# Low halves of the feed-forward's hidden blocks: which engine subtracts the odd ones

### Which function is being tuned?

```python
def _ffn(x, w1, b1, w2, b2):
    h = jax.nn.gelu(jnp.einsum('bnd,hd->bnh', x, w1) + b1)   # 256 -> 1024
    return jnp.einsum('bnh,dh->bnd', h, w2) + b2             # 1024 -> 256
```

### What was edited?

The subtractions for odd m leave GpSimd's list and enter VectorE's at the same entries. The semaphore, its counts, the buffers and ScalarE's work stay as they are.

```diff
@@ on_gpsimd
-                            elif stage in ("up0", "up1"):
-                                for m in range(lo, hi):
-                                    if m % 2 == 1:
-                                        pool.wait_ge(S[stage + "_out"], at(stage + "_out", k, m))
-                                        pool.tensor_tensor(hid_l[:, k % CH, m, :], full[:, plan_full[stage, k, m][0], :],
-                                                           hid_h[:, k % CH, m, :], ALU.subtract).then_inc(S[stage + "_lo_odd"], 1)
@@ on_vector
                                     if m % 2 == 0:
                                         dve.wait_ge(S[stage + "_out"], at(stage + "_out", t, m))
                                         split(kept(stage, t, m), hid_h[:, c, m, :], hid_l[:, c, m, :], stage + "_hi", stage + "_lo", t, m // 2)
+                                    else:
+                                        dve.wait_ge(S[stage + "_out"], at(stage + "_out", t, m))
+                                        dve.tensor_tensor(hid_l[:, c, m, :], kept(stage, t, m), hid_h[:, c, m, :], ALU.subtract
+                                                          ).then_inc(S[stage + "_lo_odd"], 1)
```

### What did one profiled run look like?

The page is one execution under the profiler, slowest core; times in us unless marked ns, Lnnn a source line. Parts: engine busy times, 40 slices in busy tenths (PEclk is TensorE's granted clock), DMA queues, the critical chain, the costliest instruction groups (busy, mean ns, idle before and its releaser), DMA issues. The chain is left out here.

```text
span 2484.0 us, 54694 instructions
## 1 busy us (share of the span) xinstructions
PE 2133.2 (86%) x20464; PEld 1451.7 (58%) x20464; DVE 1778.7 (72%) x3873; ACT 1383.1 (56%) x2556; POOL 968.4 (39%) x937
## 2 busy tenths in 40 slices
PE   2989799897998979989799897997987688999992
PEld 1656465565665656656566565665654466777871
DVE  3667858768587685876958769587695867666882
ACT  2555555555555555555555555555654555665650
POOL 4123332433334334333343343433324256334663
PEclk9999899898998989989899898998998799999995
DMA  4000000101001010010100101001000334335878
GB/s 144 18 21 27 34 27 21 39 27 46 27 21 39 27 46 27 21 40 26 46 26 21 40 27 42 31 21 40 7 21 32 116 95 124 107 109 165 255 220 235
DMA packets 77190, 152.43 MB, mean 61 GB/s; under 512 B 9420, under 2 KB 52728, under 8 KB 73480
## 3 DMA queue, kind: packets, MB, share of 16 engines
q1 hardware_dynamic: 61896, 107.83, 14.5%
q0 software_dynamic: 15040, 41.11, 4.6%
HBM read 88.39 MB, written 60.51 MB: 60 GB/s over the span
## 5 line engine op out<-in xcount | busy, mean ns | idle before, releaser
L328 PE MATMUL bank<-x_h,wah 128*128 128x384 f16 x1056 | 354.9, 336 | 1.0 <-DVE x_l L949 1.0
L329 PE MATMUL bank<-x_l,wah 128*128 128x384 f16 x1056 | 354.5, 336 | 0.0
L330 PE MATMUL bank<-x_h,wal 128*128 128x384 f16 x1056 | 353.9, 335 | 0.0
L603 POOL TENSOR_TENSOR hid_l<-full,hid_h 128x384 f16<-128x384 f32 x192 | 180.4, 940 | 357.8 <-ACT hid_h L846 357.8
L328 PE MATMUL bank<-hid_h,wah 128*128 128x384 f16 x768 | 257.9, 336 | 19.3 <-issue 16.9
L329 PE MATMUL bank<-hid_l,wah 128*128 128x384 f16 x768 | 258.7, 337 | 0.0
L330 PE MATMUL bank<-hid_h,wal 128*128 128x384 f16 x768 | 257.9, 336 | 0.0
L844 ACT ACTIVATE full<-bank,col 128x384 f32<-128x384 f32 x384 | 218.4, 585 | 54.4 <-PE bank L330 52.5
L947 DVE CAST hid_h<-full 128x384 f16<-128x384 f32 x192 | 124.4, 648 | 167.3 <-ACT full L844 165.3
L1378 POOL DMA_INDIRECT chosen_rows<-ey,goes_to x156 | 154.9, 993 | 190.1 <-ACT ey L1489 158.4
L1613 DVE TENSOR_SCALAR clipped<-bank,job_b 128x256 f32<-128x256 f32 x312 | 136.2, 478 | 105.1 <-ACT eh_h L1480 103.7
(11 more groups left out here) (304 smaller groups left out, 6517.0 us busy)
## 6 DMA issues: line engine op xcount, KB each, us to landing
raw<-patches SPq DMA_DIRECT2D x24, 1152.0 KB, 5.1
xs<-sorted_rows SPq DMA_DIRECT2D x78, 258.0 KB, 2.9
yt<-chosen_rows SPq DMA_DIRECT2D x32, 576.0 KB, 5.3
residual_dram<-hin SPq DMA_DIRECT2D x24, 384.0 KB, 2.8
staged<-residual_dram SPq DMA_DIRECT2D x32, 288.0 KB, 6.7
out<-ob SPq DMA_DIRECT2D x16, 289.0 KB
staged<-layer_weights SPq DMA_DIRECT2D x6, 768.0 KB, 4.3
out<-ob SPq DMA_DIRECT2D x16, 288.0 KB, 7.0
```

Source lines behind the costliest of these rows:

```text
L328: pe.matmul(o, wh, xh, start=(k == 0), stop=False)
L329: pe.matmul(o, wh, xl, start=False, stop=False)
L330: mm = pe.matmul(o, wl, xh, start=False, stop=(k == len(terms) - 1))
L603: pool.tensor_tensor(hid_l[:, k % CH, m, :], full[:, plan_full[stage, k, m][0], :], hid_h[:, k % CH, m, :], ALU.subtract).then_inc(S[stage ...
```

### What were the times without the change?

| | before |
| --- | --- |
| median of 3 runs | 2483.8 us |
| the profiled execution, its span | 2485.72 us, 2484.0 us |
| TensorE (PE) busy | 2133.2 us, 86% |
| VectorE (DVE) busy | 1778.7 us, 72% |
| ScalarE (ACT) busy | 1383.1 us, 56% |
| GpSimd (POOL) busy | 968.4 us, 39% |
| of this, line 603, the odd low halves | 180.4 us, 192 of 940 ns |
| granted TensorE clock, mean | 0.934 of full speed |

### What was predicted before the run?

TensorE, busy 86% of the span, was taken to bound the kernel. A net delay of 0.5 us in each of 24 tiles, 12 us, about half reaching TensorE, added 6 us and gave 2489 us, range 2474 to 2506 us.

### Did it help?

The edit cost 0.54% of the run time.

The changed kernel takes 2496.9 us (median of 4 runs, 2496.54 to 2497.41) against 2482.8 us before (4 runs, 2481.02 to 2487.42): a ratio of 1.0054, with a 95% interval of 1.0037 to 1.0071. It is slower by 14 us. In the profiled executions the spans are 2494.8 and 2484.0 us.

The account below looks back on a forecast made before the run.

Parts of the forecast that it names:

- TensorE bounds the kernel, and what counts is what the change does to VectorE's list: TensorE, busy 86% of the span, waits longest for the half sum, 52.5 us, which often follows late VectorE work.
- VectorE gains about 35 us of busy time: On VectorE, 192 added subtractions cost 107 us, less faster casts and subtractions: net some 35 us, to about 1815 us.
- The casts were to give back 57 us: VectorE's 192 casts of hid_h, 652 ns beside GpSimd's work, were to fall to 353 ns, 57 us in all.
- The even subtractions: VectorE's 192 existing subtractions, 635 ns on average against 559 seen alone, were to give back 15 us.
- The odd low halves hardly hold TensorE, 2.5 us: TensorE's wait for GpSimd's odd low halves was taken as only 2.5 us in 1200 us.
- The delay shows behind the last odd block of a stretch, reaches the late residual add and the half sum, and costs half of 12 us: VectorE goes on 0.8 us later, less 0.3; net 0.5 us in 24 tiles, 12 us, about 6 us reaching TensorE.
- The sum takes every us of wait as a us of time: The forecast added about half of 12 us of VectorE delay, 6 us, directly to the kernel's time.
- A little slower, 2489 us, 2474 to 2506: Whole kernel: 2489 us; chances 0.42 slower by over 0.3%, 0.38 within 0.3%, 0.2 faster by over 0.3%.

### Why the kernel got slower, and what the prediction had of it

The main cause is the place of two subtractions in VectorE's queue, 24 of the 192, and not the load of all. One is block 5 of the second feed-forward in even tiles, which the change puts ahead of the second norm's scaling. The other is block 7 of the first feed-forward in odd tiles, which stands behind other VectorE work while TensorE waits for it with the feed-forward's second layer. Each occurs once per step of two tiles. With the other 168 on VectorE, as in the change, it takes both: the changed kernel took 2496.9 us, with block 5 given back to GpSimd 2480.2 us, with block 7 given back 2483.4 us, with both given back 2484.3 us. With all 192 left on VectorE and only block 5 moved behind the scaling, the kernel took 2483.7 us, level with before (1.0002, 0.9993 to 1.0012), so the order of two instructions on VectorE decides. Block 5 is the heavier of the two: with the rest on GpSimd it alone took 2507.9 us, block 7 alone 2488.5 us.

What the two do to TensorE: the scaling begins about 1 us later, and TensorE's wait for the low half of the second norm, with which the router's matmuls start, goes from 0.7 to 1.45 us a step, 8 us in all over 12 steps; its idle time ahead of the feed-forward's second layer goes from 19.3 to 35.4 us in all. The steps do not grow by these waits one for one. In four of the seven steps from tile 8 to tile 22 a second drop to 1.2 GHz follows the router's wait, and these steps take 160 us in place of 157. Of the 13.4 us lost in the seven steps 7.3 us are longer busy time for the same matmuls and 6.1 us idle time. That the drop makes these steps longer was not isolated: with block 5 alone on VectorE there are steps of 160 us without it.

The Trainium skill (TensorE: Matmul & The Clock Gate, "What's actually happening") says that the clock follows how busy TensorE has been and that the moment of a change depends on where the work lies in time; the traces agree in that the second drop comes behind TensorE's waits (it was busy for 1.81 of the 4 us before it) and is there in four of seven steps with the same wait of 1.45 us.

Point by point:

- *TensorE bounds the kernel, and what counts is what the change does to VectorE's list.* Right: moving 12 instructions within VectorE's list took away the whole loss.
- *VectorE gains about 35 us of busy time.* The sum came out (34.7 us), one of its terms did not. The casts were to give back 57 us, from 652 to 353 ns; they gave 30 us (124.4 to 94.5). Sorted by whether GpSimd was computing meanwhile (its DMA issues left out), in 500 to 1700 us, 84 casts without it took 0.354 us and 36 with it 0.855 us on average; before it was 39 at 0.348 and 81 at 0.798. So the mechanism is right, but GpSimd's other work still met 36 of 120 casts. The even subtractions gave back 14 us, where 15 were forecast. The rest came from instructions the forecast had not priced, such as the residual's multiply-add, 801 to 616 ns. The Trainium skill (SBUF — State Buffer, "SBUF: two separate sides") calls the port pair that both engines share an exclusive lock: the one that comes second is blocked and does not share. The casts fit that: of the 120 in the changed kernel 97 took 0.33 to 0.36 us and the other 23 took 0.78 to 1.49 us, with none between.
- *The odd low halves hardly hold TensorE, 2.5 us.* Wrong. That was the wait put down to GpSimd by name; the same wait ahead of the second layer also stood under "issue", 19.3 us of idle time in all on the page of before. (With block 7 given back to GpSimd and counted by a semaphore of its own, the profile names it: 20.3 of 22.5 us.) With the last odd block (block 7 of the first feed-forward, in odd tiles) behind other work in VectorE's queue it became 35.4 us. By itself this costs little: with that block alone on VectorE the kernel took 2488.5 us, 4.4 us more than before in the same rounds, and with this wait as long (35.5 us) and block 5 moved behind the scaling it lost nothing. But it is one half of the pair that costs 14 us.
- *The delay shows behind the last odd block of a stretch, reaches the late residual add and the half sum, and costs half of 12 us.* This is the step that failed. The principle was right, an odd subtraction waits for ScalarE and delays the next entry of VectorE by more than its own time, but it was applied to one place only, the stretch that ends with block 7 of an even tile. There the delay did not reach the residual add: it starts 9.3 us after block 7's high half is ready before and 9.2 us after it now, as the residual's multiply-add between them takes 1.15 us in place of 1.89 for its two instructions. TensorE's waits for the half sum did not grow at all (92.0 to 88.1 us in all). The places that counted are inside the second feed-forward, ahead of the scaling of another tile's norm, and at the last odd block of an odd tile, whose low half the second layer itself waits for. The first is in no term of the sum, the second only as one of the 24 tiles whose delay was to go by the half sum.
- *The sum takes every us of wait as a us of time.* It had no term for the clock, and in the seven steps 7.3 of the 13.4 us lost are busy time at a lower clock. Waits can also grow for nothing: with only block 7 of the odd tiles' first feed-forward given back to GpSimd the wait for the router's low half stayed at 1.45 us a step, and the kernel still took 2483.4 us, with all steps at 157 us. Nor is time at the lower clock a loss by itself: with blocks 5 and 7 given back TensorE was busy for 992.8 us in the seven steps, as long as in the changed kernel (990.1), and they took 1100.0 us in place of 1112.5.
- *A little slower, 2489 us, 2474 to 2506.* The direction and range held, the size did not: 5 us forecast against the 2483.8 us known then, 14 us measured. That the direction held is in good part luck, as the delay that was priced did not reach TensorE and two others did.

Open is why the two blocks cost only together here: block 5 of the second feed-forward costs 22 to 25 us with the other 168 subtractions on GpSimd, 17 us with them and block 7 on VectorE, and nothing with the 168 alone on VectorE. The traces show that the low stretches of the clock fall on other work in each case: the longest, about 13.7 us, held 8.1 us of TensorE's busy time in the step of before that begins at 1221.6 us and 10.4 us in the same step of the changed kernel. What decides where they fall was not isolated; no kernel shifted the steps in time and changed nothing else.

### What carries over to other kernels?

Where work moves to an engine that runs its queue in order, go through all its new places in the queue and ask of each what stands right behind it and who waits for that; the load that it adds may cost nothing (168 subtractions on VectorE: no measurable difference) while two places cost 14 us. A wait of TensorE can cost more or less than its length where the clock drops nearby, so compare busy time for the same matmuls and the lengths of single steps before adding up waits. And a wait put down to "issue" ahead of a matmul that needs several inputs belongs to one of them: look for the instruction that ended just before it.

### What was not expected of the hardware?

- Small changes in waits moved the time in jumps. Kernels whose TensorE waits in seven steps differ by up to 13 us all have steps of 157 us on average (before 116.3 us idle in 1099.1; with block 7 of the first feed-forward given back to GpSimd 120.7 in 1099.4, with block 5 of the second given back 113.5 in 1099.1, with both given back 107.3 in 1100.0), and others have steps of 157 and 160 us mixed.
- The same matmuls in seven steps took between 978.7 us (block 7 given back) and 998.2 us (blocks 5 and 7 alone on VectorE) of TensorE's busy time. Among the kernels with steps of 157 us it was still between 978.7 and 992.8 us (both given back).
- Doing the block first that TensorE had waited 2.6 us for, with equal load, won nothing: 2501.2 us with block 7 of the first feed-forward moved ahead in VectorE's queue (1.0061 of before, 1.0044 to 1.0078), against 1.0054 without the move.
